# Expert lists with a slot table from one-hot matmuls, gathered tile by tile and scatter-added into token rows

## The diff under test

- The place of every token in the lists becomes a table: VectorE builds one-hot matrices of a token's row and tile within the lists, and TensorE multiplies them (32 matmuls), which gives for every slot its token and its gate (`idx`, `gate`). The scatter of the rows to `xn_rows` goes; `xn_rows` now holds the rows in token order.
- GpSimd gathers each list tile from `xn_rows` by an indirect transfer, and scatter-adds each result tile, already weighed by its gates, to the token rows in `y_rows` in DRAM, one scatter after the other. `y_rows` is filled first with X (after the shared expert's sum). The combine after the list goes; the next layer loads X from `y_rows`, and the last copies `y_rows` to the output.
- The shared expert reads the transposed rows that the router made, kept in `XT`, and its weights straight from W; its tiles come without a load and a transpose. The counts and the table are worked out among its tiles.
- Most weights of the next layer are loaded after X, two of the eight experts of layers 0 and 2 among the shared tiles. All loops are unrolled.

GpSimd, after:

```diff
-                def store(j, u, q, left):
-                    wait(pool, y_ready, EB0[l] + first + j + 1)
-                    pool.dma_start(y_rows[bass.ds(j * P, P), :], ybuf[:, u, :]).then_inc(y_stored[u], 16)
-                expert_tiles(pool, None, SLOT_TILES, store)
...
-                for i in range(NT):
-                    u = i % 4
-                    wait(pool, c_done, l * NT + i - 3 if i > 3 else 0)
-                    for k in range(TOPK):
-                        pool.indirect_dma_start(ygat[:, u, k, :], None, y_rows[:, :],
-                                                bass.IndirectOffsetOnAxis(ap=pos[:, i, k:k + 1].bitcast(U32),
-                                                                          axis=0)).then_inc(y_in[u], 16)
+                def gather(j):
+                    u = j % 2
+                    wait(pool, et_done, SLOT_TILES * l + j - 1 if j > 1 else 0)
+                    pool.indirect_dma_start(xs[:, u, :], None, xn_rows[0:ROWS_ALL, :],
+                                            bass.IndirectOffsetOnAxis(ap=idx[:, j:j + 1].bitcast(U32), axis=0)).then_inc(xs_in[u], 16)
+                def scatter(j):
+                    u = j % 2
+                    pool.wait_ge(y_ready, E0[l] + NS[l] + j + 1)
+                    wait(pool, added, 16 * (SLOT_TILES * l + j))
+                    pool.indirect_dma_start(y_rows[0:ROWS_ALL, :],
+                                            bass.IndirectOffsetOnAxis(ap=idx[:, j:j + 1].bitcast(U32), axis=0),
+                                            ybuf[:, u, :], None, compute_op=ALU.add).then_inc(added, 16)
...
+                gather(0)
+                gather(1)
+                gather(2)
+                pool.wait_ge(xb_stored, 16 * NT * (l + 1))
+                for j in range(SLOT_TILES):
+                    if j + 3 < SLOT_TILES:
+                        gather(j + 3)
+                    scatter(j)
```

TensorE, after (`take` waits for the gathered rows of a tile and transposes them):

```diff
+                for i in range(n):
+                    if i == ns - 1:
+                        pe.wait_ge(w_in, 16 * E * (l + 1))
+                    if i + 1 < n:
+                        upward(i + 1)
+                    if ns and i == ns - 3:
+                        take(0)
+                    if i + 3 >= ns + (1 if ns else 3) and i + 3 < n:
+                        take(i + 3 - ns)
+                    downward(i)
+                    if SHARED[l] and i == 1:
+                        counts()
+                    if SHARED[l] and i == 4:
+                        inverse()
```

VectorE on a list tile, after, and the table's two parts:

```diff
+                def slot_rows(j):
...
+                    wait(v, d_done, e0 + ns + j + 1)
+                    wait(v, added, 16 * (SLOT_TILES * l + j - 1))
+                    if l >= 2:
+                        then(v.tensor_tensor(ybuf[:, u, :], acc, b2b[l][:, bass.ds(e * D, D)], ALU.add))
+                        acc = ybuf[:, u, :]
+                    v.tensor_scalar(ybuf[:, u, :], acc, gate[:, j:j + 1], None, ALU.mult).then_inc(y_ready, 1)
...
+                    for c in range(0, 2 * NT, CH):
+                        v.tensor_tensor(ranks[l][:, c:c + CH, :], count[:, :].unsqueeze(1).to_broadcast([P, CH, P]),
+                                        rowf[:, c:c + CH].unsqueeze(2).to_broadcast([P, CH, P]), ALU.is_equal).then_inc(hot_ready, 1)
...
+                    for c in range(2 * NT):
...
+                        m = pe.matmul(ps[7][:, 256:256 + 2 * SLOT_TILES], ranks[l][:, c, :], val[l][:, c, :],
+                                      start=(c == 0), stop=(c == 2 * NT - 1))
```

More of the change, by code:

```diff
@@ L58 @@
 WSIZE = [DK * UP[l] + HID[l] // P * D for l in range(LAYERS)]
-ETILES = [SLOT_TILES + NT * SHARED[l] for l in range(LAYERS)]
+NS = [NT * SHARED[l] for l in range(LAYERS)]
+ETILES = [SLOT_TILES + NS[l] for l in range(LAYERS)]
+CH = 8
+ROWS_ALL = T + P
 def bass_flamingo_moe_kernel(nc, a, out, xn_tokens, xn_rows, y_rows):
@@ L235, in mark, with join @@
                 ins.then_inc(self.s, 1)
[L237 to L295, removed]
+            def join(self):
+                self.eng.wait_ge(self.s, self.count)
         FX = [0, 32, 64, 112]
@@ L319, in _ @@
                 sp.dma_start(dst, src).then_inc(ctx_in, 16)
[L321 to L328, removed]
@@ L329, in _, with weights @@
-            weights(0)
-            for l in range(LAYERS):
[L333 to L338, removed]
+            def weights(l, e):
+                sp.dma_start(W[:, e * WSIZE[l]:(e + 1) * WSIZE[l]],
+                             a[f"w{l}"][e]).then_inc(w_shared if e == E else w_in, 16)
@@ new lines, in _ @@
+            for l in range(LAYERS):
+                if l:
+                    sp.wait_ge(added, 16 * SLOT_TILES * l)
+                    for k in range(NT // 4):
+                        sp.dma_start(X[:, 4 * k:4 * k + 4, :],
+                                     y_rows[4 * k * P:(4 * k + 4) * P, :].rearrange("(i p) d -> p i d", p=P)).then_inc(x_in[k], 16)
+                    sp.wait_ge(d_done, E0[l])
+                if SHARED[l]:
+                    weights(l, E)
+                early = E if l % 2 else 6
+                for e in range(early):
+                    weights(l, e)
@@ L350, in sorted_rows_ready @@
[L350 to L356, removed]
-                def rows(i, u, q, left):
-                    wait(sp, et_done, EB0[l] + i - 1 if not (type(i) is int and i < 2) else EB0[l])
-                    src = xn_rows[bass.ds((i - first) * P, P), :] if listed[0] else xn_tokens[bass.ds(i * P, P), :]
-                    sp.dma_start(xs[:, u, :], src).then_inc(xs_in[u], 16)
@@ new lines, in _ @@
+                if l == 3:
+                    sp.dma_start(b2b[3], a["b2_3"][0:E * D].partition_broadcast(P)).then_inc(b2_in, 16)
+                for i in range(NT):
+                    wait(sp, xn_ready, FG[l] + i + 1)
+                    sp.dma_start(xn_rows[i * P:(i + 1) * P, :], xn[:, i % 2, :]).then_inc(xn_stored[i % 2], 16)
+                    if not SHARED[l]:
+                        sp.dma_start(y_rows[i * P:(i + 1) * P, :], X[:, i, :]).then_inc(xb_stored, 16)
+                if SHARED[l]:
+                    for i in range(NT):
+                        sp.wait_ge(y_ready, E0[l] + i + 1)
+                        sp.dma_start(y_rows[i * P:(i + 1) * P, :], X[:, i, :]).then_inc(xb_stored, 16)
+                        if i == 8 and not l % 2:
+                            sp.wait_ge(idx_ready, l + 1)
+                            weights(l, 6)
+                            weights(l, 7)
+                    sp.wait_ge(d_done, E0[l] + NT)
@@ new lines, in _ @@
+                if l == 0:
+                    for w in range(4):
+                        sp.dma_start(qkvo[:, w, :, :], a["qkvo"][w]).then_inc(xw_in, 16)
+                    sp.dma_start(bvr, a["bv"].partition_broadcast(P)).then_inc(xw_in, 16)
+                    sp.dma_start(orow, a["bo"].partition_broadcast(P)).then_inc(xw_in, 16)
+                if l == 1:
+                    sp.dma_start(Wqv, a["Wqv"]).then_inc(xw_in, 16)
+                    sp.dma_start(qvrow, a["bqv"].partition_broadcast(P)).then_inc(xw_in, 16)
+                    sp.dma_start(nwrow, a["nw"].partition_broadcast(P)).then_inc(xw_in, 16)
@@ new lines, in _ @@
+                if l == 2:
+                    sp.wait_ge(xb_stored, 16 * NT * (l + 1))
+                    sp.dma_start(b2b[2], a["b2_2"][0:E * D].partition_broadcast(P)).then_inc(b2_in, 16)
+                    sp.dma_start(W3x, a["W3x"]).then_inc(xw_in, 16)
+                    sp.dma_start(b3row, a["b3"].partition_broadcast(P)).then_inc(xw_in, 16)
+            sp.wait_ge(added, 16 * SLOT_TILES * LAYERS)
+            for k in range(4):
+                sp.dma_start(out[k * T // 4:(k + 1) * T // 4, :], y_rows[k * T // 4:(k + 1) * T // 4, :]).then_inc(out_stored, 16)
@@ L474, in _, with weigh @@
-                    token_tiles(pool, None, body)
+                    def weigh(i, c):
+                        u = i % 2
+                        wait(pool, e_ready, 2 * i + c + 1)
+                        for dst, k0, k1 in ((PR[:, u, c * HC:(c + 1) * HC, 0:P], 0, P),
+                                            (PL[:, u, c * HC:(c + 1) * HC, :], P, S2)):
+                            m = pool.tensor_tensor(dst, PR[:, u, c * HC:(c + 1) * HC, k0:k1],
+                                                   side[:, u, k0:k1].unsqueeze(1).to_broadcast([P, HC, k1 - k0]),
+                                                   ALU.mult)
+                        m.then_inc(p_ready, 1)
@@ new lines, in _ @@
+                    pool.wait_ge(d_done, E0[1])
+                    load(0)
+                    load(1)
+                    mask(0)
+                    mask(1)
+                    weigh(0, 0)
+                    weigh(0, 1)
+                    for i in range(NT):
+                        if i + 2 < NT:
+                            load(i + 2)
+                        if i + 1 < NT:
+                            weigh(i + 1, 0)
+                        if i + 2 < NT:
```

(296 more changed lines are left out.)

772 lines of the change are left out of this document (308 added, 464 removed).

## What the kernel has to compute

```python
x = x + tanh(g_xattn[l]) * xattn_l(layernorm(x), ctx)      # l = 0..3, four different forms
x = x + tanh(g_ffn[l])   * ffn_l(layernorm(x))

# ffn_l: 8 experts, each token goes to 2 of them (top-k of a router), with gates that weigh the two
logits = h @ gate_w                                        # 2048 x 8
gates, experts = top_k(logits, 2)                          # then softmax, sigmoid or the like
y = sum_k gates[:, k] * expert[experts[:, k]](h)
y = y + shared_expert(h)                                   # layers 0, 2 and 3 only
# expert(h): layer 0 silu(h W1) W2 (1024 hidden), layer 1 (silu(h W1) * (h W2)) W3 (512 hidden),
#            layer 2 relu with biases (1024 hidden), layer 3 gelu with biases (512 hidden)
```

## Baseline

| what | before |
|---|---|
| time, median of 3 | 2200.64 us |
| profiled execution, its span | 2189.9 us |
| TensorE matmul, busy | 1809.6 us (83%) |
| VectorE busy | 941.9 us (43%) |
| GpSimd busy | 554.1 us (25%) |
| chain that ended last, by engine | PE 77%, DVE 7%, issue 6%, POOL 5%, DMA 3% |
| chain, upward blocks (L860) and downward blocks (L871) | 29% and 25% |

### One profiled run, no edit

How to read it: one execution, slowest core, us unless ns; L and a number is a source line. 1 busy time by engine, 2 the same in 40 slices (tenths; PEclk the granted TensorE clock), 3 DMA queues, 4 the chain that set the end, 5 groups by cost and what they waited for, 6 DMA issues and landing times.

```text
span 2189.9 us, 39820 instructions
## 1 busy us (share of the span) xinstructions
PE 1809.6 (83%) x11386; PEld 1606.9 (73%) x11387; DVE 941.9 (43%) x2051; ACT 489.4 (22%) x1601; POOL 554.1 (25%) x700
## 2 busy tenths in 40 slices
PE   4889999996399995399963896999999955889990
PEld 2579999996177774399962785898999943679990
DVE  3542222223577774154545375432222234354434
ACT  1111111111155453011100101222332310222330
POOL 1046000002554551422233000460000032051125
PEclk9999999998599995699985596999999975589995
DMA  9322011111223100211122072221111125221214
GB/s 393 133 74 84 29 36 36 38 34 61 90 80 117 41 6 17 80 48 48 48 68 94 10 297 68 68 82 31 36 38 34 36 65 191 81 99 62 72 62 120
DMA packets 73287, 169.94 MB, mean 78 GB/s; under 512 B 13917, under 2 KB 51857, under 8 KB 68369
## 3 DMA queue, kind: packets, MB, share of 16 engines
q1 hardware_dynamic: 49233, 103.45, 13.4%
q0 software_dynamic: 24000, 65.86, 9.2%
HBM read 118.53 MB, written 50.72 MB: 77 GB/s over the span
## 4 chain that ended last, share of the span: by engine, by line
PE 77%; DVE 7%; issue 6%; POOL 5%; DMA 3%; ACT 1%; DVEq 1%; SPq 0%; POOLq 0%; ACTq 0%
PE ps L860 29%; PE ps L871 25%; POOL arena L534 4%; PE ps L546 3%; PE ps L850 2%; PE ps L657 2%; PE ps L627 2%; DVE xn L1061 1%; POOL xn_rows L508 1%; PE ps L644 1%; PE ps L814 1%; PE ps L830 1%; PE ps L730 1%; PE ps L731 1%; PE ps L585 1%
## 5 line engine op out<-in xcount | busy, mean ns | idle before, releaser
L871 PE MATMUL ps<-W,arena 128*128 x2512 | 576.2, 380 | 0.6 <-ACT arena L1032 0.6
L871 PEld LDWEIGHTS ps<-W,arena 128*128 128x128 f32 x2512 | 462.2, 190 | 55.6 <-issue 1.0
L860 PEld LDWEIGHTS ps<-xT,arena 128*128 128x128 f32 x3520 | 412.9, 193 | 11.4 <-issue 5.9
L860 PE MATMUL ps<-xT,arena 128*128 128x128 f32 x3520 | 414.0, 276 | 4.7 <-DVE arena L1442 2.5
L517 POOL DMA_DIRECT2D y_rows<-tiles x156 | 117.4, 753 | 878.4 <-DVE tiles L1521 457.3
L1032 ACT ACTIVATE arena<-ps,b1T 128x128 f32<-128x128 f32 x660 | 182.7, 379 | 429.7 <-PE ps L860 429.7
L1442 DVE COPY arena<-W 128x2048 f32 x110 | 136.0, 1236 | 325.8 <-PE ps L860 324.8
L860 PEld LDWEIGHTS ps<-xT,W 128*128 128x128 f32 x2128 | 255.8, 194 | 9.1 <-issue 4.4
L860 PE MATMUL ps<-xT,W 128*128 128x128 f32 x2128 | 256.9, 278 | 3.4 <-issue 3.4
L546 PE MATMUL ps<-ident,xn 128*128 128x128 f32 x288 | 89.8, 415 | 172.5 <-DVE xn L1061 111.7
L546 PEld LDWEIGHTS ps<-ident,xn 128*128 128x128 f32 x288 | 43.9, 205 | 212.0 <-issue 121.7
(11 more groups left out here) (228 smaller groups left out, 1972.9 us busy)
## 6 DMA issues: line engine op xcount, KB each, us to landing
W<-in_w SPq DMA_DIRECT2D x18, 2048.0 KB, 16.1
tiles<-xn_rows SPq DMA_DIRECT2D x156, 128.0 KB, 2.0
y_rows<-tiles POOLq DMA_DIRECT2D x156, 128.0 KB, 2.0
W<-in_w SPq DMA_DIRECT2D x8, 1536.0 KB, 6.3
W<-in_w SPq DMA_DIRECT2D x9, 1024.0 KB, 4.8
xn_tokens<-xn SPq DMA_DIRECT2D x48, 128.0 KB, 1.7
tiles<-xn_tokens SPq DMA_DIRECT2D x48, 128.0 KB, 2.0
xn_rows<-misc POOLq DMA_DIRECT2D x7, 640.0 KB, 23.8
```

The source lines that it names most:

```text
L860: m = pe.matmul(ps[2 * u + c // 4][:, c % 4 * P:(c % 4 + 1) * P], w1[l % 2][u][:, k * up + c * P:k * up + (c + 1) * P], xT[:, u, k, :], st ...
L871: m = pe.matmul(ps[4 + 2 * u][:, 0:D], hT[:, u, c * P:(c + 1) * P], W[:, bass.ds(e * WSIZE[l] + (DK * up + c * D), D)], start=(c == 0), st ...
```

## On the chip

Slower: a run takes 21.8% more time than it did.

The time went from 2199.46 us to 2678.49 us (medians of four runs each; 2671.95 to 2682.80 after). The ratio is 1.2175, with a 95% interval of 1.2142 to 1.2208: the change made the kernel slower by 479 us. The profiled execution after has a span of 2675.0 us, beside 2189.9 us before.

A forecast was written before the change was run, and what follows sets the result against it. The prediction took TensorE to set the time in the expert lists, with gathers behind scatters now stalling each tile. It summed 2200.6 + 397 - 180 = 2418 us, so 2420 us, range 2290 to 2580.

The forecast's parts named there:

- The path between two tiles: Expert lists: VectorE's scaling, scatter's issue, gather's issue and landing take 5.7 or 6.1 us between a tile and coming rows.
- Gathers queued behind scatter data: On GpSimd's transfers in the lists: gathers waiting behind scatter data could push the time upward; no size given.
- The rest of the tile, kept at its old time: Expert lists: only stalls of about 2.1, 2.1, 2.5 and 4.3 us are added per tile, +397 us over 36 tiles.
- A lower clock: Expert lists: TensorE, idle part of each tile, may be granted a lower clock, pushing the time upward; no size given.
- The saving: Mostly outside the lists: combines, layer 1's scatter and routing go, less the added work; net about -180 us.
- layer 1's scatter: Before layer 1's list: a scatter as long as a combine's 40 us of gathers goes away.
- the hidden routing: Routing that the shared tiles now cover: estimated to save another 30 us.
- what replaces them: Per layer, a last scatter and a 2 MB reload or copy, about 12 us, plus the slot table, about 7 us where unhidden.
- The way to a faster time: Lists: isolated gather or scatter costs far less, TensorE hides it, only the saving stays, about 2020 us; faster had 0.17.

## Looking back

### Why the prediction was right in direction and too small

**The cause.** The change loses its time in the expert lists: GpSimd issues the gather of a coming tile behind the scatter-add of a tile that TensorE has just finished, so the gathered rows come too late for the next tile. With the gather put one tile earlier in GpSimd's program, and nothing else touched, the kernel took 2057.62 us instead of 2678.49, and less than the 2193.71 us of the kernel before beside it. This order, with the time that the two indirect transfers take, is the main cause of the 479 us.

**The path between two tiles: right.** The forecast put 5.7 us (6.1 in layers 2 and 3) from a tile's last matmul to the landing of the next rows. The trace shows 5.4 us in layer 0, 5.6 in layer 1, 5.8 in layer 2 and 5.9 in layer 3. That it came so close is in part luck, since two errors nearly cancelled: the gather's issue was counted beside its landing, although the 2.75 us of the landing start with the issue, and the scatter-add was given 1.25 us where it takes 1.58 and a gap of 0.30, with another 0.27 until GpSimd takes it up. Gathers queued behind scatter data, one of the two pushes upward that the forecast named, did not show: the median gather landed after 2.8 us.

**The rest of the tile, kept at its old time: the step that failed.** The forecast took the tile before (7.24, 5.52, 7.24 and about 3.7 us), added what the upward block does not cover, 11.0 us over the four layers, and came to 397 us. The wait itself was sized well: TensorE waited 367.7 us for gathered rows. But the lists grew by 685 us, since the work behind the wait, which the forecast left at the times of a full pipeline, took longer too. Two things were missing.

First, the clock. A lower clock was named in the forecast as a push upward, but it got no number. In most tiles TensorE waits 2.0 us in layer 0, 1.0 to 2.1 in layer 1, 2.4 in layer 2 and 4.2 in layer 3, and what follows the wait then often runs at the lower of the two levels, 1.2 GHz in place of 2.4: layer 1's downward block took up to 3.67 us in place of 1.73, and the mean granted clock in that list was 0.86 where it had been 0.99. With matmuls added that nobody reads, only to fill the wait, the clock there was 1.00, the same block took 2.00 us, and the kernel 2529.23 us: the clock was about 149 us of the loss. The Trainium skill describes these two levels (TensorE: Matmul & The Clock Gate, Part 1: The HAM clock gate) and says that an idle engine is given the lower one. The trace of the kernel before agrees: in the 52 us of its last combine TensorE did nothing, and the granted clock was 0.53. What the forecast lacked is a price: at the lower level a downward block of 8 records behind a wait costs about 1.7 us more (3.66 against 2.00 us).

Second, what TensorE does behind a wait no longer overlaps. In the kernel before the two transposes cost 0.22 us and the downward block followed at once. Behind the wait the transposes took 0.44 us, 0.43 to 0.46 us passed before the first downward matmul, and the block took 3.73 us instead of 3.46 in layer 0. With the clock kept up by the added matmuls, most tiles came every 10.1, 8.4, 10.5 and 8.9 us in layers 0 to 3; the forecast's tiles were 9.3, 7.6, 9.7 and 8.0. At 0.8 us a tile this is about 115 us over 36 tiles of four layers, an estimate. 397 + 149 + 115 = 661 us of the 685. The rest is not of the wait as far as is known: with the gather issued earlier the lists of layers 0 and 2 still were 10 us longer each than before (404.2 against 394.5 us, 413.9 against 404.1).

**The saving: right in total.** The forecast took -180 us for the combine, layer 1's scatter and the hidden routing, less what replaces them (the slot table's 7 us counted in every layer; counted once, its terms give -200). Outside the lists the kernel became 200 us shorter (963.9 to 764.1 us). Its terms were not measured one by one, and the total is in part luck: between the lists of layers 0 and 1, where a combine and a scatter of 45 us each were to go, the gain was 52 us, and before the first list, where neither stood, it was 31.

**The way to a faster time: it did not come about as put.** It asked for transfers far cheaper than the rows showed. They were no cheaper: the gather landed after 2.75 us, as in the kernel before, and the scatter-add after 3.8. It is the place of the gather that decides: issued a tile earlier, the same transfers are hidden in layers 0 to 2.

### What to carry to other kernels

When loads move to an engine that also stores results, follow its program order: a load behind a store inherits every wait of that store, and one tile of lead more can be worth a quarter of the kernel's time. Work out the period of the loop that this closes (last matmul, scaling, scatter's issue, gather, transposes), and take the blocks behind the wait at the times they have behind a wait, cold, not at those of a full pipeline. Where a periodic wait appears in TensorE's stream, price the lower clock as well: here filling the wait gave back 149 us of the 479.

### What the runs showed of the hardware

- An indirect scatter that adds in DRAM (128 rows of 1 KB) occupied GpSimd for 1.59 us and landed 3.8 us after its issue began (median; the quickest 3.6); the plain indirect gather of the same size took 1.00 us and landed after 2.8. Scatter-adds that the program makes follow one another started no closer than 4.3 us in any of the runs. For a transfer issued by GpSimd the Trainium skill gives a fixed part of about 2.0 us and a rate of 436 GB/s (DMA: Bandwidth & Descriptors, Anatomy of one DMA), an estimate of 2.3 us for 128 KB; the gather here is 0.5 us above it and the scatter-add 1.5 us.
- With a wait of 1.0 to 2.1 us in most tiles, much of the work behind it in layer 1 ran at the lower clock (downward blocks of 1.99 to 3.67 us for 8 records, mean granted clock 0.86). In layer 0, with a wait of 2.0 us and twice the downward work per tile, most blocks kept the higher one (3.73 us for 16 records, 0.97); in layer 2, with the same work as layer 0 and a wait of 2.4 us, most did not (4.9 to 6.6 us for 16 records, 0.84).
- Filling a wait with matmuls that nobody reads made the kernel 149 us faster (2678.49 to 2529.23 us), because the work behind the wait kept its clock (1.00 in the lists).
